# A decoder layer on 8 cores: block 0 ahead of block 1, and one product in plain fp32

**Profiler page.** The page is one execution under the profiler, slowest core; times in us unless marked ns, Lnnn a source line. Parts: engine busy times, 40 slices in busy tenths (PEclk is TensorE's granted clock), DMA queues, the critical chain, the costliest instruction groups (busy, mean ns, idle before and its releaser), DMA issues.

```text
span 101.8 us, 3100 instructions; the slowest of 8 cores (99.5 to 101.8 us)
## 1 busy us (share of the span) xinstructions
PE 78.8 (77%) x1314; PEld 68.7 (67%) x1314; DVE 78.3 (77%) x130; ACT 58.6 (58%) x106; POOL 30.9 (30%) x38
## 2 busy tenths in 40 slices
PE   0009997999999997578746997799589897999900
PEld 0009996999896875365635966687479796999900
DVE  3927899996662558675968999999995778689871
ACT  5054225799889698738497852640893946266000
POOL 7700435079998000505000000000000489620040
PEclk9999999999999999999999999999999999999995
DMA  1999899810009800000000000000000000000113
GB/s 33 230 232 337 272 322 313 300 54 6 0 13 331 293 8 6 0 0 6 0 0 0 6 0 6 0 0 6 0 0 6 0 6 0 0 0 0 46 57 103
DMA packets 4764, 7.63 MB, mean 75 GB/s; under 512 B 1168, under 2 KB 2704, under 8 KB 4496
## 3 DMA queue, kind: packets, MB, share of 16 engines
q1 hardware_dynamic: 4608, 7.19, 23.0%
q10 hardware_dynamic: 144, 0.26, 0.8%
HBM read 6.92 MB, written 0.52 MB: 73 GB/s over the span
## 4 chain that ended last, share of the span: by engine, by line
PE 46%; DVE 33%; ACT 6%; DMA 6%; issue 5%; POOLq 1%; POOL 1%; DVEq 0%; ACTq 0%
DVE heads_a L991 8%; DVE e_max L980 8%; PE big L276 7%; PE pair L420 6%; DMA xT_in<-in_xt 6%; PE pair L276 5%; PE pair L543 5%; PE pair L289 4%; PE big L289 4%; PE big L451 2%; PE big L343 2%; PE pair L358 2%; DVE heads_b L884 2%; PE pair L374 2%; ACT T_hi L620 2%
## 5 line engine op out<-in xcount | busy, mean ns | idle before, releaser
L1176 POOL TENSOR_TENSOR w_lo<-q_par,w_hi 128x512 fp32r<-128x512 f32 x2 | 3.0, 1530 | 32.8 <-ACT w_hi L620 32.8
L742 ACT ACTIVATE heads_b<-pair 128x512 f32<-128x512 f32 x16 | 8.6, 590 | 4.5 <-PE pair L467 4.5
L980 DVE TENSOR_REDUCE e_max<-big 128x16 f32<-128x1024 f32 x8 | 9.7, 1214 | 1.4 <-PE big L451 1.4
L467 PE MATMUL pair<-ident,heads_a 128*128 128x128 f32 x64 | 8.7, 279 | 2.0 <-DVE heads_a L991 1.2
L991 DVE TENSOR_TENSOR heads_a<-big,e_max 128x1024 f32<-128x1024 f32 x8 | 9.8, 1225 | 0.3
L467 PEld LDWEIGHTS pair<-ident,heads_a 128*128 128x128 f32 x64 | 6.8, 140 | 4.1 <-issue 4.1
L289 PE MATMUL big<-T_hi,w_hi 128*128 128x256 f32 x8 | 2.4, 398 | 7.7 <-ACT w_hi L620 7.7
L543 PE MATMUL pair<-w2q,w_lo 128*128 128x256 f32 x32 | 8.2, 292 | 0.0
L543 PE MATMUL pair<-w2q,w_hi 128*128 128x256 f32 x32 | 7.9, 282 | 0.0
L289 PEld LDWEIGHTS big<-T_hi,w_hi 128*128 128x128 f32 x8 | 1.9, 290 | 7.6 <-ACT T_hi L620 7.6
L486 PE MATMUL pair<-heads_b,vx_bd 128*32 128x64 f32 x256 | 5.4, 220 | 2.1 <-ACT heads_b L742 2.1
(11 more groups left out here) (149 smaller groups left out, 238.3 us busy)
## 6 DMA issues: line engine op xcount, KB each, us to landing
w_raw<-in_w SPq DMA_DIRECT2D x2, 1024.0 KB, 7.7
xT_in<-in_xt SPq DMA_DIRECT2D x2, 256.0 KB, 6.1
decay<-in_c_decay SPq DMA_DIRECT2D x1, 512.0 KB, 7.8
cT_in<-in_ct SPq DMA_DIRECT2D x2, 256.0 KB, 6.2
x_in<-in_x SPq DMA_DIRECT2D x2, 256.0 KB, 9.5
out<-x_b SPq DMA_DIRECT2D x4, 128.0 KB, 1.7
heads_a<-in_wqk ACTq DMA_DIRECT2D x1, 256.0 KB, 5.8
heads_a<-in_wqk SPq DMA_DIRECT2D x1, 256.0 KB, 6.0
```

The source lines that it names most:

```text
L467: mm = eng.transpose(turn_bank[r % 2][:, q // 2, q % 2 * P:(q % 2 + 1) * P], flat[:, (4 * r + q) * P:(4 * r + q + 1) * P], ident[:, :])
L742: eng.activation(pT[i % 2][:, r, :, :, :].rearrange("p a b c -> p (a b c)"), turn_bank[r % 2].rearrange("p a b -> p (a b)"), ACT.Exp, scal ...
L980: eng.tensor_reduce(e_max[n][:, heads], score_rows(half), AX.X, ALU.max).then_inc(S["xm"], 1)
```

**Starting point.**

| what | before |
|---|---|
| median of 3 runs | 104.36 us (104.11 to 104.72) |
| the profiled execution | 103.84 us |
| span of its slowest core (core 1) | 101.8 us; the eight cores 99.5 to 101.8 us |
| TensorE (PE) busy | 78.8 us, 77% |
| VectorE (DVE) busy | 78.3 us, 77% |
| ScalarE (ACT) busy | 58.6 us, 58% |
| GpSimd (POOL) busy | 30.9 us, 30% |
| chain that ended last | PE 46%, DVE 33%, ACT 6%, DMA 6%, issue 5% |
| busy tenths in 40 slices, PE | `0009997999999997578746997799589897999900` |
| the same, DVE | `3927899996662558675968999999995778689871` |

**Reference program.**

```python
# x, ctx: (64, 64, 256); 16 retention heads of 16, 32 cross heads of 8
Q, K, V = (einsum('bsh,nhd->bnsd', X, W) for W in (W_Q, W_K, W_V))
Q, K = xpos(Q, scale), xpos(K, 1 / scale)               # pairs swapped, times tables of sine and cosine
Y = einsum('bnst,bntv->bnsv', einsum('bnsd,bntd->bnst', Q, K) * D, V)   # D: decay by lag
Yn = (Y - Y.mean(-1)) / sqrt(Y.var(-1) + EPS) * gn_weight + gn_bias     # per head
G = X @ W_G
x = layernorm(x + (G * sigmoid(G) * Yn) @ W_O)
...
score = einsum('bhqd,bhkd->bhqk', q(x), k(ctx)) / sqrt(8)
x = layernorm(x + softmax(score) @ v(ctx) @ Wfc.T + bfc)
...
w_q = sign(w) * (abs(w) >= 0.7 * mean(abs(w)))          # for w1 and for w2
x = layernorm(x + gelu(x @ w1_q.T + b1) @ w2_q.T + b2)
```

**Change tried.** The query product of block 0 is made by `first_query`: four matmuls in plain fp32 that read the loaded operands, in place of twelve in fp32r that read their high and low parts. The high and low parts of the query weights, which block 1 still needs, are made later. From the variances on, the lists of TensorE, ScalarE, VectorE and GpSimd are in a new order: the variances, gating, output projection, first norm, cross queries and first scores of block 0 come before most of those of block 1; the first norm of block 1 follows the first softmax tile. The context keys of block 0 go to `row_bank`, those of block 1 to `mix_bank`, the context values to bank 2 of `big`, the spread values to `banks[0][0]`, and the first output rows of block 1 to `row_bank`. The mean of the first feed-forward weight and that of the second are taken apart, and so are their thresholds. The products with the values (`prob_values`) are called for each half c, with the second call closing the step. The first feed-forward products of block 0 wait for the part of the softmax that frees their bank, and not for all of it. The diff leaves out the body of `prob_values`, the renamed buffers in ScalarE's copies, and the late steps of VectorE, where the norm of block 0 is applied ahead of the last subtraction.

```diff
@@ -188,7 +188,7 @@
 
 
         turn_bank, mix_bank, row_bank = banks[0], banks[1][1], banks[1][0]
-        key_bank = [banks[0][0], big[:, 1, :, :]]
+        key_bank, value_bank, spread_bank = [row_bank, mix_bank], big[:, 2, 0, :], banks[0][0]
 
         names = """ident_in x0_in x1_in xT0_in xT1_in qw_in kw_in xpos_in small_in v_in g_in decay_in c0_in c1_in mean_in xq_in
             kv_in pick_in wo_in gn_in ones_in wfc_in b1_in w1_in w2_in bias_in centre_in x_store
@@ -290,12 +290,21 @@
                                             start=(u == 0 and kc == 0), stop=(u == 2 and kc == KC - 1))
                 mm.then_inc(S[step], 1)
 
+            def first_query():
+
+                landed(eng, "xT0_in")
+                landed(eng, "qw_in")
+                for oc in range(KC):
+                    mm = split_product(big[:, WQ, oc, :],
+                                       [(qk_raw[:, WQ, kc, oc * P:(oc + 1) * P], xT_in[0][:, kc, :]) for kc in range(KC)])
+                mm.then_inc(S["q"], 1)
+
             def query_key(n, w):
 
                 done(eng, "xTh", n)
-                eng.wait_ge(S["w_hi"], w + 1)
+                eng.wait_ge(S["w_hi"], 2 - w)
                 project(w, T_hi[n], T_lo[n], big[:, w, :, :] if n == 0 else banks[1][w], "qk"[w],
-                        lambda: done(eng, "xTl", n), lambda: eng.wait_ge(S["w_lo"], w + 1))
+                        lambda: done(eng, "xTl", n), lambda: eng.wait_ge(S["w_lo"], 2 - w))
 
             def centred_values():
 
@@ -368,49 +377,52 @@
                 landed(eng, "mean_in")
                 done(eng, "sqd", n)
                 if n == 0:
+                    done(eng, "gp", 0)
+                else:
                     done(eng, "kx_sb", 0)
-                else:
-                    done(eng, "vx_sb", 0)
                 eng.matmul(banks[n][0].rearrange("p c n -> p (c n)"), head_mean[:, :],
                            y_b[n][:, :, :].rearrange("p c n -> p (c n)"), start=True, stop=True).then_inc(S["var"], 1)
 
             def ctx_keys(n):
                 done(eng, "cTl", n)
                 if n == 0:
-                    done(eng, "gp", 0)
+                    done(eng, "gp", 1)
                 else:
-                    tile_done(eng, "rm", 1, 1)
-                eng.wait_ge(S["w_late"], 2)
+                    done(eng, "yg", 1)
+                eng.wait_ge(S["w_late"], 1)
                 project(WXK, cT_hi[n], cT_lo[n], key_bank[n], "kx_ps")
...
-            def weight_means():
+            def weight_means(k):
 
                 eng.wait_ge(S["w_zero"], 1)
-                eng.wait_ge(S["w_abs"], 2)
-                done(eng, "qx", 1)
-                eng.matmul(row_bank[:, 0, 0:2], all_mean[:, :], abs_sum[:, :], start=True, stop=True)\
+                eng.wait_ge(S["w_abs"], k + 1)
+                if k == 0:
+                    tile_done(eng, "a1", 1, 1)
+                else:
+                    done(eng, "qx", 1)
+                eng.matmul(row_bank[:, 0, k:k + 1], all_mean[:, :], abs_sum[:, k:k + 1], start=True, stop=True)\
                    .then_inc(S["w_abs_all"], 1)
 
             def value_spread():
 
                 landed(eng, "pick_in")
                 done(eng, "vx_sb", 0)
-                tile_done(eng, "rm", 1, 1)
+                done(eng, "x1Tl", 0)
                 for s in range(2):
-                    mm = eng.matmul(big[:, 3, s, :], pick[:, s, :], vx[:, :], start=True, stop=True)
+                    mm = eng.matmul(spread_bank[:, s, :], pick[:, s, :], vx[:, :], start=True, stop=True)
                 mm.then_inc(S["vd"], 1)
 
             def out_rows(n, o, a, w, step):
@@ -423,15 +435,17 @@
             def ret_out(n):
                 landed(eng, "wo_in")
                 done(eng, "z", n)
-                out_rows(n, lambda t: banks[n][t][:, 0, :], lambda t, kc: y_g[n][:, kc, t * P:(t + 1) * P], wo_sb, "o1")
+                out_rows(n, lambda t: banks[0][t][:, 0, :] if n == 0 else row_bank[:, t, :], lambda t, kc: y_g[n][:, kc, t * P:(t + 1) * P], wo_sb, "o1")
 
             def x1_transposes(n):
                 landed(eng, "ident_in")
+                if n == 1:
+                    eng.wait_ge(S["w_thr"], 1)
                 transposes(x1[n], banks[n][0], "x1T", n, "x1d")
 
             def cross_queries(n):
                 done(eng, "x1Tl", n)
-                eng.wait_ge(S["w_late"], 1)
+                eng.wait_ge(S["w_late"], 2)
                 project(WXQ, T_hi[n], T_lo[n], banks[0][1] if n == 0 else row_bank, "xq")
 
             def cross_scores(n, t):
...
@@ -512,7 +527,7 @@
                 if u == 0:
                     eng.wait_ge(S["w_quant1"], 2)
                 if n == 0:
-                    eng.wait_ge(S["xd"], 2 * NB * TP)
+                    eng.wait_ge(S["xd"], 2 * NB * TP - 1 + u // 2)
                 else:
                     part_done(eng, "h", 0, u)
                 for oc in range(2):
...
@@ -557,52 +572,57 @@
             gate_inputs(1)
             ret_values(0, 0)
             ret_values(0, 1)
+            ret_scores(1)
+            variances(0)
             ctx_keys(0)
-            ret_scores(1)
+            ret_values(1, 0)
+            ret_values(1, 1)
+            ret_out(0)
             ctx_values()
-            ret_values(1, 0)
-            variances(0)
-            ret_values(1, 1)
+            x1_transposes(0)
+            variances(1)
+            cross_queries(0)
+            value_spread()
+            cross_scores(0, 0)
+            ret_out(1)
             ctx_keys(1)
-            variances(1)
-            ret_out(0)
-            value_spread()
-            ret_out(1)
-            x1_transposes(0)
-            cross_queries(0)
-            x1_transposes(1)
-            cross_scores(0, 0)
-            cross_queries(1)
             shift_transposes(0, 0, 0)
             shift_transposes(0, 0, 1)
             cross_scores(0, 1)
             shift_transposes(0, 0, 2)
             shift_transposes(0, 0, 3)
-            prob_values(0, 0)
+            weight_means(0)
+            x1_transposes(1)
+            prob_values(0, 0, 0)
+            cross_queries(1)
+            prob_values(0, 0, 1)
+            cross_scores(1, 0)
             shift_transposes(0, 1, 0)
             shift_transposes(0, 1, 1)
-            weight_means()
-            cross_scores(1, 0)
             shift_transposes(0, 1, 2)
             shift_transposes(0, 1, 3)
-            prob_values(0, 1)
+            prob_values(0, 1, 0)
+            prob_values(0, 1, 1)
+            weight_means(1)
             shift_transposes(1, 0, 0)
             shift_transposes(1, 0, 1)
             cross_scores(1, 1)
             shift_transposes(1, 0, 2)
             shift_transposes(1, 0, 3)
             cross_out(0)
-            prob_values(1, 0)
+            prob_values(1, 0, 0)
             shift_transposes(1, 1, 0)
             shift_transposes(1, 1, 1)
+            prob_values(1, 0, 1)
+            x2_transposes(0)
             shift_transposes(1, 1, 2)
             shift_transposes(1, 1, 3)
-            x2_transposes(0)
-            prob_values(1, 1)
             feed_forward(0, 0)
+            prob_values(1, 1, 0)
+            prob_values(1, 1, 1)
             feed_forward(0, 1)
+            feed_forward(0, 2)
             cross_out(1)
-            feed_forward(0, 2)
             feed_forward(0, 3)
             hidden_out(0, 0)
             x2_transposes(1)
...
@@ -776,9 +796,9 @@
             eng.dma_start(qk_raw[:, WQ, :, :], wqk[WQ].rearrange("p (k n) -> p k n", k=KC)).then_inc(S["qw_in"], 16)
             eng.preload_act_table_set("exp_and_others")
             input_high("xT", 0)
-            query_key_high(WQ)
             query_key_high(WK)
             input_high("xT", 1)
+            query_key_high(WQ)
             gate_weight_high()
             value_weight_high()
             query_parities(0)
@@ -790,55 +810,55 @@
             value_parities(1)
             gate_tanh(1)
             input_high("cT", 0)
+            eng.preload_act_table_set("natural_log_exp_and_others")
+            squares(0)
             input_high("cT", 1)
-            squares(0)
-            eng.preload_act_table_set("natural_log_exp_and_others")
+            head_logs(0)
+            head_rstd(0)
             cross_keys(0, 0)
             cross_keys(0, 1)
+            squares(1)
+            weight_signs(0)
+            norm_rstd(0, 1)
             cross_values()
-            weight_signs(0)
-            head_logs(0)
-            head_rstd(0)
-            squares(1)
-            cross_keys(1, 0)
+            high_part("x1T", 0)
             head_logs(1)
             head_rstd(1)
+            cross_queries(0)
+            cross_values_spread(0)
+            cross_values_spread(1)
+            weight_sizes(0)
+            cross_keys(1, 0)
+            exponent(0, 0, 0)
+            exponent(0, 0, 1)
             cross_keys(1, 1)
-            cross_values_spread(0)
-            norm_rstd(0, 1)
```

(124 more changed lines are left out.)

**After the run.** Change in run time: +5.2%.

The changed kernel takes 110.19 us (median of 4 runs, 109.62 to 110.30) against 104.54 us for the kernel before in the same session. The ratio is 1.052, with a 95% interval of 1.042 to 1.062: slower by about 5.6 us, where 101.9 us was forecast.

The account below looks back on a forecast made before the run. VectorE was taken to set the pace from the first softmax until the feed-forward, then TensorE. From 104.4 us, 3 us less through the softmax and 0.5 us more in the opening gave 101.9 us, range 100.0 to 104.3.

Parts of the forecast that it names:

- the opening's delay: Before the values: low parts of inputs and weights behind the first shuffle, about 1.3 us of VectorE, values 0.5 us later.
- Block 0's gated rows: Before the first softmax: finished some 4 us earlier than 35.6 us, as the variances no longer wait behind the keys.
- the first softmax maximum: Start of the softmax: near 42 to 43 us, about 5 us ahead of 47.63, without the wait for block 1's keys.
- The mechanism: Before the softmax, 24 to 45 us: block 0's chain fills VectorE's 8.0 us of idle time; block 1's norm moves into the softmax.
- The term: In the softmax: block 1's sums, statistics, norm and low part on VectorE give back about 2 us of the gain.
- the forecast 3 us less: Through the softmax: gain left from the earlier first maximum, about 5 us, after about 2 us go back.
- The opening: From the query product to the values: nearly even, query product 0.4 us earlier, values perhaps 0.5 us later.
- The forecast end, 10.2 us: Block 0's query product in the opening: starts near 6.5 us, takes about 3.9 us, ends 0.4 us earlier than before.
- The way in which the time could end slower: TensorE passes on the opening's delay; shared-bank waits from 42 to 70 us eat 3 us: 104.9 us; slower overall 0.11.

**Why the prediction was wrong.**

**The main cause.** TensorE ran out of instructions. In the changed kernel it stands still for 4.49 us in the middle of the last retention values, 98 matmul records into a step of 128 that waits for nothing, because the 16 KB of instructions that follow were fetched only at 35.29 us, near the end of a 1 MB load of the feed-forward weight w2. A shorter stall of 1.04 us comes before it, in the retention scores. In the kernel before the same fetch starts at 29.68 us, ahead of that load. After the idle time the granted clock is at 0.52 of full speed, about the lower level of 1.2 GHz, from 37.6 to 42.4 us, and eight records of plain fp32 take 3.73 us there instead of 1.97. The one core of eight whose clock stayed up through a stall of 3.67 us took 1.99 us for them. With only the start of the w2 load moved behind the first output rows, the changed kernel took 104.84 us instead of 110.19. With that load started earlier in the kernel before, nothing else changed, that kernel went from 104.99 to 108.94 us and had a stall of the same kind. Moved later there, it changed nothing: 105.12 against 104.98 us. When the fetch was asked for is in no trace; that it waited behind the load is inferred from these three runs, and from the time between TensorE's going on from the first stall and the packet: 5.5 to 6.7 us in the eight cores of the changed kernel, 2.9 to 3.0 us in the eight with the load moved.

**Point by point.**

- TensorE would stay busy from 24 to 35 us and at most pass the opening's delay on; instructions had no term. The prediction treated the order of TensorE's steps there as free, as long as the semaphores allowed it. This is the step that failed. Before the change, twelve products of 128x256 for the context keys stood between two dense runs of small matmuls. Without them the 252 records up to the first stall are used up in about 2.3 us (25.29 to 27.59), against some 3.5 us for as many before (24.50 to 28.04), and TensorE stands for 1.04 us in the scores. With the keys put back between them, that stall was gone in seven cores of eight. The second and larger one is the collision with the load of w2, which the scores of block 1 release. The two hang together: in the kernel before, without the first stall, the next packet starts 0.5 to 2.1 us after TensorE has come to its place, ahead of the load; behind the first stall it starts no sooner than 2.9 us after. With both the load moved and the keys put between, two cores of eight had the later packet without the first stall, and stood for 1.4 and 1.9 us with no load beside them. What makes the packet late stays open.
- Block 0's gated rows would come some 4 us earlier and the first softmax maximum about 5 us earlier: the rows came 2.5 us earlier, with 1.04 us lost to the first stall and about 0.7 to the opening. The maximum came 2.9 us later, at 50.55 against 47.63 us. The mechanism was right: with the w2 load moved, it started at 45.10 us in the slowest core; with the keys also between the runs, in the cores without a stall, it comes 26.5 to 26.7 us after the first values product, against 31.0 us in the kernel before. That is 4.4 us earlier.
- VectorE would set the pace from the first softmax on, and about 2 us of the gain would be given back to block 1's norm there. The term was mis-sized, it is 3.6 us. From the first maximum to block 1's cross output lie 35.75 us, against 32.13, and in a core without any stall 35.76. From the first maximum to the end it is 57.6 to 57.8 us in every core of the five profiles with the new order, stall or not, and 54.1 to 54.2 in the six cores of the kernel before whose clock stayed up there. VectorE's maxima and subtractions were 52% of the chain that ended last in this stretch, and are 13% in that core, where TensorE's work and ScalarE's copies stand in their place; block 1's norm, output rows and keys now lie in the stretch. The five steps of VectorE that the term stood for (sums, statistics, their join, norm and low part of block 1) take 0.74, 0.74, 0.30, 0.73 and 0.69 us, or 3.2 us together. That these make most of the 3.6 us is argued from the rows; no run took them out. About 2.6 us of this are there by the last maximum (76.31 minus 50.55, against 70.83 minus 47.63). Another 1.0 us is block 0's second norm, now applied ahead of the last subtraction, which starts 2.25 us after its maximum instead of 1.23. So with the load moved and the keys between the dense runs the new order breaks nearly even: 104.42 us, 0.996 of the kernel before (0.992 to 1.000), and not the forecast 3 us less. The stalls explain the slowdown, and this term why little is left of the gain.
- The opening would be nearly even, with the values 0.5 us later: they start at 17.33 us against 16.59, so 0.74 us in the slowest core, and 1.1 us in the mean of the cores (16.56 against 15.43). This mean varies with the run: 15.8 to 16.6 us in four profiles with the plain product, 15.0 to 15.6 in four without it. The plain fp32 product ended sooner, as expected: the shuffle behind it starts at 9.94 us and not at 10.70. The forecast end, 10.2 us, did not follow from its own start and length, 6.5 and 3.9, which make 10.4; it began at 6.04 and took 3.75. What came late were the low parts behind that shuffle; one of them took 1.78 us (12.37 us on), where the one before it took 0.69. With the product undone the kernel took 110.25 us, so undoing it takes away none of the slowdown.
- The way in which the time could end slower was said to be more waits in the shared banks, at 104.9 us: the mechanism is another, and the time was 110.19 us. No wait on a shared bank explains the loss, as one altered wait in the list of loads removes it.

**What to carry to other kernels.**

A stretch of many small matmuls used up TensorE's instructions fastest here: when steps are reordered, look at how many instructions stand back to back, and put a few large products between dense runs. A stall named "issue" in the middle of a step, at the same record in every core, was a fetch that came late; look in the DMA view for the instruction packet and for what was loading beside it, and give a large load a release that falls where TensorE is busy with long matmuls. What such a stall costs is its length and, if the clock falls, what runs at the lower level behind it: here the difference was 3.57 us of stall, and 1.74 us in the output rows and 0.43 in the 30 records before them. And where a chain is moved ahead of another, see what the other costs where it goes: here 3.6 of the 4.4 us won.

**What the runs showed of the hardware.**

- In the kernels before and after, an instruction packet of 16 KB took 0.9 to 1.4 us, and in the changed kernel TensorE went on 1.3 us after the end of a late one (27.34 to 28.63 us, and 36.36 to 37.64; 1.2 to 1.5 us in all eight cores).
- Used up in 2.3 us, the 252 records ahead of the scores' stall ended in one; used up in 3.5 us (the kernel before) and 3.8 us (the keys put between) they did not, but for 0.3 us in one core.
- Beside a load of 1 MB such a packet started at 35.29 us, 6.7 us after TensorE had gone on from the stall before it (28.63 us). With the load moved it started 3.0 us after that (31.88 and 28.91 us in the slowest core), so the load is put at 3.7 us, an estimate from these two. The Trainium skill, in "DMA: Bandwidth & Descriptors", section "Queues, rings and completion order", says that a DMA engine takes its queues in turn, one packet each. No quick turn is seen here, if the fetch was asked for as early as with the load moved: it came when the load was almost through.
- Whether the fetch wins the race against the load differs from core to core in one execution. With the keys between the dense runs, the spans of one execution lie from 100.2 to 105.6 us by that, with the same program on all cores.
- Idle times of 4.49, 4.41, 2.80 and 1.94 us were followed by matmuls at the lower clock, those of 0.92 and 1.47 us were not (output rows 1.99 us). Neither was one of 3.67 us, in core 7 of the changed kernel: its granted clock was 1.00 through the stall and behind it, and it had the shortest span of the eight, 103.7 us.
